# An AdaLN block on eight cores: reordered second norm, adapter and gate products alternating, and seven decoded tiles stashed instead of nine

**Trace summary.** The page is one execution under the profiler, slowest core; times in us unless marked ns, Lnnn a source line. Parts: engine busy times, 40 slices in busy tenths (PEclk is TensorE's granted clock), DMA queues, the critical chain, the costliest instruction groups (busy, mean ns, idle before and its releaser), DMA issues.

```text
span 837.0 us, 8228 instructions; the slowest of 8 cores (810.6 to 837.0 us)
## 1 busy us (share of the span) xinstructions
PE 775.5 (93%) x2980; PEld 524.2 (63%) x2980; DVE 509.7 (61%) x794; ACT 498.0 (59%) x448; POOL 32.8 (4%) x66
## 2 busy tenths in 40 slices
PE   1899998899286999999999999789999999999998
PEld 1476887788164454454444348667777777777775
DVE  5474768887039698888879867544454745451302
ACT  1016625468003866776776777689999997783100
POOL 0112000000100000000000001000000000000000
PEclk7888887788766999999999999779999999999999
DMA  8994997982985386577485347424636335432001
GB/s 247 298 306 161 327 278 221 305 285 78 184 244 121 124 228 164 185 199 208 145 196 176 127 125 270 165 68 175 218 122 254 111 127 205 158 112 75 4 1 50
DMA packets 59465, 147.42 MB, mean 176 GB/s; under 512 B 6712, under 2 KB 30328, under 8 KB 56456
## 3 DMA queue, kind: packets, MB, share of 16 engines
q1 hardware_dynamic: 51712, 119.04, 46.1%
q0 software_dynamic: 7712, 27.86, 11.2%
HBM read 123.54 MB, written 23.33 MB: 175 GB/s over the span
## 4 chain that ended last, share of the span: by engine, by line
PE 65%; DVE 10%; DMA 5%; ACT 3%; SPq 2%; issue 2%; DVEq 0%; ACTq 0%
PE ps L1326 19%; PE ps L1243 15%; PE ps L1343 10%; PE ps L1223 4%; PE ps L1196 4%; PE ps L1332 3%; PE ps L1226 3%; DMA kl_scratch<-masked_sb 2%; PE ps L1190 2%; DMA qs_sb<-qh_scratch 2%; ACT decs_sb L629 2%; DVE decs_sb L765 2%; PE ps L1339 1%; SPq L445 1%; DMA cods_sb<-dcodes_d 1%
## 5 line engine op out<-in xcount | busy, mean ns | idle before, releaser
L629 ACT ACTIVATE decs_sb<-decs_sb,cuts_sb 128x3072 f32<-128x3072 f32 (+2 forms) x170 | 326.2, 1925 | 2.8
L1326 PE MATMUL ps<-h_sb,gu_ring_sb 128*128 128x256 f32 (+1 forms) x704 | 164.6, 388 | 0.0
L1326 PEld LDWEIGHTS ps<-h_sb,gu_ring_sb 128*128 128x128 f32 (+1 forms) x704 | 132.2, 191 | 28.0 <-issue 8.4
L716 ACT ACTIVATE pt_sb<-ps 128x512 f32<-128x512 f32 x136 | 80.9, 598 | 59.5 <-PE ps L1223 37.8
L629 ACT ACTIVATE decs_sb<-cods_sb,cuts_sb 128x3072 f32<-128x3072 int32 (+3 forms) x34 | 65.1, 1920 | 39.3 <-DMA cods_sb<-dcodes_d 39.3
L1243 PE MATMUL ps<-pt_sb,v_fix_sb 128*33 128x512 f32 x160 | 83.9, 609 | 0.0
L1343 PE MATMUL ps<-x_sb,d_ring_sb 128*128 128x256 f32 (+1 forms) x352 | 81.9, 386 | 0.0
L1115 PE MATMUL ps<-xt_sb,wkc_sb 128*128 128x256 f32 x256 | 71.6, 446 | 5.9 <-DVE raw_sb L842 2.8
L765 DVE SCALAR_TENSOR_TENSOR decs_sb<-cods_sb,decs_sb 128x1024 f32<-128x1024 f32 (+3 forms) x36 | 74.7, 2079 | 2.1 <-DVE cods_sb L762 0.5
L1343 PEld LDWEIGHTS ps<-x_sb,d_ring_sb 128*128 128x128 f32 (+1 forms) x352 | 65.2, 190 | 17.2 <-issue 9.3
L1115 PEld LDWEIGHTS ps<-xt_sb,wkc_sb 128*128 128x128 f32 x256 | 56.9, 226 | 20.7 <-issue 5.2
(11 more groups left out here) (151 smaller groups left out, 818.8 us busy)
## 6 DMA issues: line engine op xcount, KB each, us to landing
wm_sb<-wmod_d POOLq DMA_DIRECT2D x40, 512.0 KB, 11.5
stash<-decs_sb SPq DMA_DIRECT2D x27, 512.0 KB, 8.9
cods_sb<-gcodes_d SPq DMA_DIRECT2D x21, 512.0 KB, 5.9
cods_sb<-ucodes_d SPq DMA_DIRECT2D x21, 512.0 KB, 6.5
cods_sb<-dcodes_d SPq DMA_DIRECT2D x21, 512.0 KB, 5.6
gu_ring_sb<-stash SPq DMA_DIRECT2D x18, 512.0 KB, 5.8
xt_sb<-xt_d SPq DMA_DIRECT2D x8, 1024.0 KB, 17.4
xtok_sb<-x_d SPq DMA_DIRECT2D x8, 1024.0 KB, 10.6
```

The source lines that it names most:

```text
L629: ins = act.activation(decs[0:rows, b:b + count, 0:cols], source[0:rows, b:b + count, 0:cols], ACT.Prelu, scale=scale, bias=cuts[0:rows, i ...
L716: act.activation(pt[at % PT_RING][:], st_ps[at % ST_BANKS], ACT.Exp, scale=SCALE).then_inc(p_ready, 1)
L1326: last = pe.matmul(out, w[:, k * n:(k + 1) * n], h2[:, k, :], start=(k == 0), stop=False)
```

**Starting point.**

| stretch, us | what runs | busy us: TensorE / VectorE / ScalarE | granted TensorE clock |
|---|---|---|---|
| 84 to 110 | front, blocks | 26.00 / 16.45 / 18.93 | 0.81 |
| 110 to 136 | front, blocks | 23.23 / 21.47 / 6.07 | 0.79 |
| 136 to 162 | front, blocks | 23.77 / 19.34 / 14.93 | 0.75 |
| 162 to 188 | front, blocks | 26.00 / 23.39 / 12.70 | 0.81 |
| 188 to 214 | last key block, a query product | 26.00 / 15.99 / 17.51 | 0.86 |
| 214 to 240 | stores and loads of keys and queries | 7.80 / 5.44 / 0.60 | 0.60 |
| 400 to 480 | attention | 79.98 / 68.64 / 59.44 | 1.00 |
| 530 to 540 | second norm | 6.98 / 3.71 / 4.19 | 0.67 |
| 540 to 548 | norm's end, adapter product | 6.76 / 3.88 / 7.18 | 0.56 |
| 548 to 560 | feed-forward, first step | 9.70 / 6.25 / 11.18 | 0.74 |
| 600 to 650 | feed-forward | 50.00 / 23.19 / 49.15 | 1.00 |
| 650 to 700 | feed-forward | 50.00 / 29.28 / 46.38 | 1.00 |
| 750 to 800 | feed-forward, decoding ends | 50.00 / 11.05 / 9.34 | 1.00 |

**Computes.**

```python
mod = (silu(c) @ wmod).reshape(1, 6, 1, -1)          # sa, ca, ga, sb, cb, gb
h = layernorm(x) * (1 + ca) + sa                     # x: 1 x 2048 x 1024, eps 1e-5
x = x + ga * attention(h)                            # causal, rotary, 32 heads of 32, 8 key/value heads
h = layernorm(x) * (1 + cb) + sb                     # the second norm
# feed-forward, 1024 -> 2752 -> 1024; Wg, Wu, Wd are decoded from 4-bit codes
# (NF4 table of 16 values, one scale per 64 weights)
y1 = h @ Wg + h @ g_lora_a @ g_lora_b                # adapters of rank 16
y2 = h @ Wu + h @ u_lora_a @ u_lora_b
x3 = relu(y1) * y2
x = x + gb * (x3 @ Wd + x3 @ d_lora_a @ d_lora_b)
```

**Modification.**

- Stash: seven tiles instead of nine. One tile is finished in the front instead of three, and ScalarE passes over two there instead of four. Sixteen units in the attention groups, as before.
- Before the second norm ScalarE does one pass of the next tile instead of three, and its Sqrt table is loaded ahead of the passes; the tile's other passes go into the feed-forward's steps.
- The sum of squares is spread over all partitions by a product with the full 1/1024 matrix, 128x256, instead of two columns; ScalarE takes the root of all 128x256, VectorE the reciprocal and a correction step, and the product with the identity that spread `r` falls away.
- In step 0 of the feed-forward the adapter product and the gate product alternate over k, and the two adapter terms come last.
- The order of the feed-forward's tiles begins 7, 0, 1, 8, 2, 9, 10 instead of 9, 0, 10, 1, 11, 2, 12, and the passes are dealt out over 20 steps instead of 19: 95 pass instructions (77 over whole tiles, 18 over single units of the narrow last tile) instead of 78 (60 and 18).

```diff
-STASHED = 9
-DIRECT = NF - STASHED
+STASHED = 7
+KEPT_AHEAD = 2
+DIRECT = NF - STASHED - 1
-UNITS_IN_BLOCK = (0, 0, 3, 0, 3, 0, 3, 0)
+UNITS_IN_BLOCK = (0, 0, 0, 0, 3, 0, 0, 0)
+LINES_OF_BLOCK = {1: (0, 0), 2: (0, 1), 5: (1, 0), 6: (1, 1)}
-PASSES_BEFORE_X1 = 3
+PASSES_BEFORE_X1 = 1
...
-        in_lines = [(3 * f + u, 1 if f == NF - 1 else 3, i) for f in range(STASHED + 2, NF) for i in range(LINES) for u in range(3 if f == NF - 1 else 1)]
-        lines_of_step = [-(-i * len(in_lines) // (NF - 3)) for i in range(NF - 2)] + [len(in_lines)] * 3
+        in_lines = [(3 * f + u, 1 if f == NF - 1 else 3, i) for f in range(STASHED + 1, NF) for i in range(LINES) for u in range(3 if f == NF - 1 else 1)]
+        in_lines = in_lines[PASSES_BEFORE_X1:]
+        decoded_at, lines_of_step = {STASHED - 1: -1, STASHED: -1}, [0]
+        for i in range(NF):
+            at, share = lines_of_step[-1], -(-(i + 1) * len(in_lines) // (NF - 2))
+            while at < min(share, len(in_lines)) and decoded_at[in_lines[at][0] // 3 - 2] < i:
+                at += 1
+                f = in_lines[at - 1][0] // 3
+                if at == len(in_lines) or in_lines[at][0] // 3 != f:
+                    decoded_at[f] = max(i, step_of[f] - RING)
+            lines_of_step.append(at)
...
 # ScalarE
-                tile_lines(0, range(LINES // 2))
                 for b in range(1, NBLK):
...
-                    tile_lines(b // 2, range(b % 2 * LINES // 2, (b % 2 + 1) * LINES // 2))
+                    if b in LINES_OF_BLOCK:
+                        f, part = LINES_OF_BLOCK[b]
+                        tile_lines(f, range(part * LINES // 2, (part + 1) * LINES // 2))
...
+                act.activation(work[:, 3, :], vmask[:, 0, 0:2], ACT.Sqrt)
                 tile_lines(STASHED, range(LINES))
                 tile_lines(STASHED + 1, range(PASSES_BEFORE_X1))
-                act.activation(work[:, 3, :], vmask[:, 0, 0:2], ACT.Sqrt)
                 for j in range(KD):
                     act.wait_ge(centred, j + 1)
                     act.activation(squares[:, j, :], h2[:, j, :], ACT.Square).then_inc(squared, 1)
-                root(NBLK)
+                act.wait_ge(var_done, 1)
+                act.activation(relu[0][:], var_ps, ACT.Sqrt, bias=eps[:]).then_inc(root2_done, 1)
...
-                tile_lines(STASHED + 1, range(PASSES_BEFORE_X1, LINES))
                 act.wait_ge(z_done, 1)
...
 # VectorE
                 dve.wait_ge(var_done, 1)
-                dve.tensor_scalar(work[:, 0, :], var_ps, EPS, None, ALU.add).then_inc(var_ready, 1)
-                dve.wait_ge(sqrt_done, NBLK + 1)
-                inverse_root(dve, chain, work, r_c[:, NBLK, :]).then_inc(r2_ready, 1)
-                dve.wait_ge(r2_done, 1)
+                root2, r2, near = relu[0][:], x3[0][:], x3[1][:]
+                dve.wait_ge(root2_done, 1)
+                chain.link(dve.reciprocal(r2, root2))
+                chain.link(dve.tensor_tensor(near, r2, r2, ALU.mult))
+                chain.link(STT(near, var_ps, EPS, near, ALU.add, ALU.mult))
+                chain.link(dve.tensor_scalar(near, near, -0.5, 1.5, ALU.mult, ALU.add))
+                chain.link(dve.tensor_tensor(r2, r2, near, ALU.mult))
                 for j in range(KD):
-                    dve.tensor_tensor(h2[:, j, :], h2[:, j, :], r2_ps, ALU.mult).then_inc(n2_ready, 1)
+                    dve.tensor_tensor(h2[:, j, :], h2[:, j, :], r2, ALU.mult).then_inc(n2_ready, 1)
                 decode(3 * STASHED + DN, 2)
-                decode_tile(STASHED + 1)
...
 # TensorE
-                    for t in range(2):
-                        last = pe.matmul(var_ps[:, t:t + 1], squares[:, j, t * P:(t + 1) * P], inv_d[:, 0:1], start=(j == 0 and t == 0),
-                                         stop=(j == KD - 1), skip_group_check=True)
+                    last = pe.matmul(var_ps, inv_d[:], squares[:, j, :], start=(j == 0), stop=(j == KD - 1))
                 last.then_inc(var_done, 1)
-                pe.wait_ge(r2_ready, 1)
-                for t in range(2):
-                    last = spread(r2_ps[:, t * P:(t + 1) * P], r_c[:, NBLK, t:t + 1], ident[:])
-                last.then_inc(r2_done, 1)
...
+                halves = [gu_ps[0][:, u * OWN:(u + 1) * OWN] for u in (G, U)]
+                for k in range(KD):
+                    pe.wait_ge(h2_ready, k + 1)
+                    last = pe.matmul(z_ps, lora_a[:, k, :], h2[:, k, :], start=(k == 0), stop=(k == KD - 1))
+                    pe.matmul(halves[G], gu_ring[G][:, k * P:(k + 1) * P], h2[:, k, :], start=(k == 0), stop=False, skip_group_check=True)
+                last.then_inc(z_done, 1)
+                for k in range(KD):
+                    last = pe.matmul(halves[U], gu_ring[U][:, k * P:(k + 1) * P], h2[:, k, :], start=False, stop=False, skip_group_check=True)
+                last.then_inc(gu_used, 2)
+                pe.wait_ge(lora_b_in[0], DMA)
+                pe.wait_ge(z_copied, 1)
+                for u in (G, U):
+                    last = pe.matmul(halves[u], lora_b[0][:, u, 0:P], z[:], start=False, stop=True, skip_group_check=True)
+                last.then_inc(up_done, 1)
```

More of the change, by code:

```diff
@@ L107 @@
 G, U, DN = range(3)
-STASHED = 9
-DIRECT = NF - STASHED
+STASHED = 7
+KEPT_AHEAD = 2
+DIRECT = NF - STASHED - 1
 UNITS = 3 * NF
 STASH_UNITS = 3 * STASHED
-UNITS_IN_BLOCK = (0, 0, 3, 0, 3, 0, 3, 0)
+UNITS_IN_BLOCK = (0, 0, 0, 0, 3, 0, 0, 0)
+LINES_OF_BLOCK = {1: (0, 0), 2: (0, 1), 5: (1, 0), 6: (1, 1)}
 UNITS_IN_GROUP = (2,) * NKV
-PASSES_BEFORE_X1 = 3
+PASSES_BEFORE_X1 = 1
 SCALED_TOGETHER = 4
 def feed_order():
-    order, kept, made = [], list(range(STASHED)), list(range(STASHED, NF))
-    for i in range(NF):
-        order.append(made.pop(0) if (i * DIRECT) % NF < DIRECT else kept.pop(0))
+    order, kept, made = [STASHED, *range(KEPT_AHEAD)], list(range(KEPT_AHEAD, STASHED)), list(range(STASHED + 1, NF))
+    left = NF - len(order)
+    for i in range(left):
+        order.append(made.pop(0) if (i * DIRECT) % left < DIRECT else kept.pop(0))
     return order
@@ L264, in adaln_block @@
         stats, mv, work, sign = sb("stats", [P, 2, 2, 6]), sb("mv", [P, 2, 2]), sb("work", [P, 4, 2]), sb("sign", [P, KD])
-        cuts = sb("cuts", [P, LINES])
+        cuts, eps = sb("cuts", [P, LINES]), sb("eps", [P, 1])
         lora_a = sb("lora_a", [P, KD, LORA_ROWS])
@@ L332, in adaln_block @@
         y_ps = [ps[:, 4 + j // 2, j % 2 * OWN:(j % 2 + 1) * OWN] for j in range(KD)]
-        mean_ps, var_ps, r2_ps = ps[:, 4, 0:OWN], ps[:, 5, 0:2], ps[:, 6, 0:OWN]
+        mean_ps, var_ps = ps[:, 4, 0:OWN], ps[:, 5, 0:OWN]
         gu_ps = [ps[:, b, :] for b in range(3)]
@@ L356, in adaln_block @@
         o_free, wo_used, late_wo_in = sem("o_free"), sem("wo_used"), [sem(f"late_wo_in{k}") for k in range(KD - WO_RING)]
-        o_done, xres_in, x1_ready, mean_done, centred, squared, var_done, r2_ready, r2_done, n2_ready, h2_ready = (sem(n) for n in (
-            "o_done", "xres_in", "x1_ready", "mean_done", "centred", "squared", "var_done", "r2_ready", "r2_done", "n2_ready", "h2_ready"))
+        o_done, xres_in, x1_ready, mean_done, centred, squared, root2_done, var_done, n2_ready, h2_ready = (sem(n) for n in (
+            "o_done", "xres_in", "x1_ready", "mean_done", "centred", "squared", "root2_done", "var_done", "n2_ready", "h2_ready"))
         (lora_in, z_done, z_copied, up_done, relu_done, x3_done, gu_used, d_used, y_done, y_ready, dlora_in, y_out) = (
@@ L379, in adaln_block @@
         step_of = {f: i for i, f in enumerate(FEED)}
-        in_lines = [(3 * f + u, 1 if f == NF - 1 else 3, i) for f in range(STASHED + 2, NF) for i in range(LINES) for u in range(3 if f == NF - 1 else 1)]
-        lines_of_step = [-(-i * len(in_lines) // (NF - 3)) for i in range(NF - 2)] + [len(in_lines)] * 3
-        tiles_of_step = [[f for f in range(STASHED + 2, NF) if lines_of_step[i] <= max(at for at, (n, _, _) in enumerate(in_lines) if n // 3 == f) < lines_of_step[i + 1]]
-                         for i in range(NF)]
-        units_after_step = (3 * (STASHED + 2) + 3 * np.cumsum([len(t) for t in tiles_of_step])).tolist()
+        in_lines = [(3 * f + u, 1 if f == NF - 1 else 3, i) for f in range(STASHED + 1, NF) for i in range(LINES) for u in range(3 if f == NF - 1 else 1)]
[9 more added lines that the diff above has]
+            lines_of_step.append(at)
+        tiles_of_step = [[f for f in range(STASHED + 1, NF) if decoded_at[f] == i] for i in range(NF)]
+        units_after_step = (3 * (STASHED + 1) + 3 * np.cumsum([len(t) for t in tiles_of_step])).tolist()
         assert units_of_block[-1] % 3 == 0 and units_of_group[-1] + 2 == STASH_UNITS and units_after_step[-1] == UNITS
@@ L550, in _ @@
                     load_step(i)
-                for n in range(sent, 3 * (STASHED + 2) + UNIT_BUFS):
+                for n in range(sent, 3 * (STASHED + 1) + UNIT_BUFS):
                     load_unit(n)
@@ L889, in _ @@
```

(13 more changed lines are left out.)

**After the run.** Run time went down by 1.1%.

The changed kernel took 828.65 us (median of 4 runs, 828.17 to 829.83) against 838.11 us of the kernel before (median of 4 runs). The ratio is 0.989 with a 95% interval of 0.9845 to 0.9935: about 1.1% faster. A ratio with an interval leaves out executions in which the cores of one die ran slower at a lower granted clock, so it can differ a little from the quotient of the medians.

A forecast was written before the change was run, and what follows sets the result against it. TensorE was taken to bound attention and feed-forward, with front and norm as chains across engines. The sum was 838 - 5 (front) - 3 (norm) - 5 (first step) + 10 (feed-forward) = 835, shaded to 834 us, range 822 to 846.

The forecast's parts named there:

- The front gains 5 us, at most 9.: Front: with two decoded tiles fewer on VectorE's chain, TensorE's 5 us of waits and little more are gained, at most 9.
- The norm gains 3 us.: Second norm: about 3 us from the variance product, 0.8 from the table load, about 1 lost to root and reciprocal; net 3.
- The 0.8 us that was counted for the earlier table load: Norm: loading the table earlier gains 0.8 us, counted within the norm's net 3 us.
- The first step ends 5 us sooner by alternating, without TensorE's stop behind three passes.: Feed-forward's first step: alternating without the stop and low clock behind three Prelu passes ends it about 5 us sooner.
- ScalarE's lead is used up near step 10 and the feed-forward loses 10 us.: Feed-forward: ScalarE falls 1.5 us a step behind; TensorE loses about 8 us by step 16, code loads add perhaps 2.
- code loads: Feed-forward: ScalarE's waits for code loads, 12.1 us before, were to add perhaps 2 us to the loss.

**Why the prediction's range held and which of its steps were wrong.**

The main cause of the outcome is the front: with two decoded tiles fewer there, the first score product begins 14.9 us earlier in the median and 18.8 us earlier from slowest core to slowest core. The last key product comes 4.0 us earlier, the key stores behind it another 2.1 us, and the largest part, 8.4 us, is an order of loads. The end of a query product releases two weight loads of 512 KB. In the kernel before they went out on seven of eight cores ahead of or among the small query loads that the first score product waits for, and the last of those took 15.4 us to land (core 2); in the changed kernel they went out behind them on all eight, and it took 7.6 us (core 5). On the 64 cores of the eight traces it is 9.0 to 11.5 us from the first key load to the score product where the last pair of these query loads went out first (34 cores), and 14.4 to 21.0 us where it did not (30 cores). One wait that kept the weight loads and three small ones back in the kernel before, with nothing else changed, brought the stretch from the first key load to the score product from 18.4 us to 9.0 to 10.4 us and the time down by 0.8% (ratio 0.9922).

Why the order changed is known in part. The key stores are 2.1 us earlier, and the query product ends 18.1 us behind the start of the last key product instead of 14.9 us on six cores, because TensorE was granted 0.81 of its clock there and not 1.00. With the same front at a clock of 1.00 (the new split alone) the old order and its 17.6 to 19.1 us came back. So this part of the gain hangs on the clock, and why that clock was granted is open. Against the front's gain stand 10.1 us that ScalarE's passes cost in the feed-forward: with 37 us of them left out, the stretch fell from 278.0 to 267.9 us.

- "The front gains 5 us, at most 9." Wrong in size, and this is the step that failed. It looked at TensorE's busy share, 125 of 130 us, at the waits between blocks and at the 1.9 us by which a rotation came late. The key products did end 4.0 us earlier and the key stores another 2.1 us, so this part was right. But the wait of 17.3 us for the query loads was taken as fixed, and it was the largest one of the front; in the changed kernel it was 6.0 us. It was not asked which other loads went out beside them and what released those.
- That it was the traffic or the work of the two tiles alone, as was thought after the result, is not so on cores at a clock of 0.81. With the traffic put back by itself the first score products began there at 208.8 to 212.7 us, with the work by itself at 207.8 and 209.2, and in the changed kernel at 210.1 to 212.8. Both runs stayed below the kernel before (ratios 0.987 and 0.984). They ran on another chip, on which the changed kernel did not run, so it isn't known how near they come to it. Nearer full clock the work does cost: TensorE stopped in the blocks, and the score products began at 202.0 to 216.9 us against 195.3 to 200.7. That in the kernel before the decoding waited for late codes (10.0 to 25.2 us a core, none in the changed kernel) and so delayed rotation and stores is read from its trace; it was not put back as a whole.
- "The norm gains 3 us." Wrong: 0.8 us lost in the median, and 1.4 against the 9.0 us of the quickest cores before. The 5.67 us of the variance product were read from a core whose clock had fallen in that stretch (0.67 from 530 to 540 us); at full clock they were 3.78 us, and the new product takes 3.72. The product with the full matrix thus saves almost nothing, while the stretch from the variance product's end to the first adapter product grew from 3.9 to 5.3 us (core 3 in both), of which the reciprocal over 256 columns is 1.75. The 0.8 us that was counted for the earlier table load is of the right size on the slowest core (the squares begin 1.05 us behind the first centred row there and 0.45 after) and 0.2 us or less on four others. A run with only the new norm and the first step had a ratio of 1.0006 (0.9964 to 1.0049).
- "The first step ends 5 us sooner by alternating, without TensorE's stop behind three passes." Right in direction, too large: 18.9 to 16.2 us, a gain of 2.7, since six of the eight cores took 18.8 or 18.9 us before, and only cores 2 and 5 took 20.5; the rows that were used are core 2's. The stop was read rightly, but the alternation was not needed to end it: with the passes moved out of the step and the products in their old order it took 15.9 to 16.8 us.
- "ScalarE's lead is used up near step 10 and the feed-forward loses 10 us." Right: 10.1 us in the median, 8.0 to 12.3 by core, with TensorE's stops before the down products of steps 10 and 11 on the slowest core. Two points of the mechanism were off: code loads added nothing (ScalarE's waits for codes fell from 12.1 to 4.1 us), and only 6.7 us were stops; the group of products behind each took 5.41 and 6.23 us instead of 3.72.
- The sum of 835 us and the 834 us given were 5 to 6 us above the measured 828.65. The range of 822 to 846 held, and in part by luck: a front undersized by 10 to 14 us was partly offset by a norm and a first step that gained 6 us less than counted in the median.

**What to carry to other kernels.**

Where a chain ends on a wait for small loads, look at what every other queue issues within those microseconds and at which event releases it; two releases from different engines are a race, which TensorE's clock can decide either way from one execution to the next; one wait settled it here for 0.8% of the time. Read a term of the sum from a core at full clock, and from several cores: the slowest core's rows mix the price of an instruction with that of its clock. And when work is moved to an engine that had waited 60 us, look where in time that waiting lies: 57.9 of the 60.7 us lay in the last six steps, from 750 us on. Of the 28.8 us that were left all lay in the last three, and the bottleneck had lost its 10 us long before.

**What the runs showed of the hardware.**

The granted clock of the front varied between runs and cores with the same instructions. In the changed kernel all eight cores stood at 0.81 from 84 to 188 us, with TensorE busy without a gap; in the run with the split alone all eight stood at 1.00 from 84 to 162 us with the same front. The last key product began at 188.8 us in the one and at 166.2 us in the other (medians). The Trainium skill, "TensorE: Matmul & The Clock Gate", Part 1, tells of a peak-current limiter that grants 13/16 of the clock once three cores of a die run dense matmuls, and holds it for the whole die. The 0.81 agrees with 13/16; that all eight cores also ran the same products at 1.00 does not agree, and neither does the die as its unit: with the traffic put back, cores 0 and 1 began their blocks at 1.00 while cores 2 and 3 of the same die stood at 0.81, and in the run with fewer passes cores 2 and 3 stood at 1.00 and cores 0 and 1 at 0.81. The measurement decides.

Of six query loads of 64 KB each the last took 15.4 us to land with two loads of 512 KB and three of 92 KB issued among them from another engine's queue (core 2 before), and 5.9 us without (the same core with the one wait added). The Trainium skill, "DMA: Bandwidth & Descriptors", section "Queues, rings and completion order", says that each DMA engine takes turns between the queues that have work, a packet at a time; the runs agree with that, though they don't show the turns themselves.

A faster front is not worth its full gain: at clock 1.00 the key products ended 22.6 us earlier than at 0.81 and the scores began only 13.3 us earlier (198.1 against 211.4), as the stretch from key load to score product was again 18.2 us instead of 10.1. There TensorE ended the query product early enough for the weight loads to meet the query loads: they went out 14.9 us behind the start of the last key product, at 0.81 18.1 us. That reading rests on the trace; the wait was not tried on that kernel.
